# A six-stage transformer kernel: loads on two queues, the order around the router, a split inner tile, and the bias of v

**Profile.** One profiled execution on the slowest core, in us unless ns is written; L12 is line 12 of the kernel. 1 busy time (PEld: TensorE's weight loads), 2 busy tenths in 40 slices (PEclk: granted clock), 3 DMA queues, 4 the chain that ended last, 5 costly groups with the idle time before them and its releaser, 6 DMA issues.

```text
span 202.1 us, 4116 instructions; the slowest of 8 cores (199.7 to 202.1 us)
## 1 busy us (share of the span) xinstructions
PE 192.4 (95%) x1593; PEld 160.3 (79%) x1593; DVE 107.6 (53%) x394; ACT 89.8 (44%) x193; POOL 34.9 (17%) x78
## 2 busy tenths in 40 slices
PE   6879999999999999999899999999989999999994
PEld 4679997887868768788699998798867677688883
DVE  2495855563652661652766557791047941579300
ACT  2454424726657575565422332334247265432430
POOL 6185522022020120220400002131020000203200
PEclk9999999969999999999999999999999999999999
DMA  5999999700000000000000000000000000000000
GB/s 88 297 289 347 332 361 321 264 3 0 3 0 0 2 3 0 0 3 0 0 0 3 2 0 3 0 0 3 0 0 5 0 5 0 3 0 0 3 0 26
DMA packets 3157, 11.96 MB, mean 59 GB/s; under 512 B 449, under 2 KB 961, under 8 KB 2881
## 3 DMA queue, kind: packets, MB, share of 16 engines
q1 hardware_dynamic: 3138, 11.71, 18.3%
HBM read 11.58 MB, written 0.13 MB: 58 GB/s over the span
## 4 chain that ended last, share of the span: by engine, by line
PE 82%; DVE 8%; ACT 3%; DMA 3%; issue 2%; SPq 1%; DVEq 0%
PE ps L335 9%; PE ps L381 8%; PE ps L571 8%; PE ps L583 4%; PE ps L494 4%; PE ps L499 4%; PE ps L370 3%; PE ps L372 3%; PE ps L371 3%; DMA w<-w_in 3%; PE ps L600 2%; PE ps L652 2%; PE ps L425 2%; PE ps L438 2%; PE ps L321 2%; PE ps L341 2%
## 5 line engine op out<-in xcount | busy, mean ns | idle before, releaser
L1295 POOL TENSOR_TENSOR rstd<-mv,mhalf 128x1 f32<-128x1 f32 x28 | 15.0, 549 | 124.5 <-DVE mv L963 124.5
L335 PE MATMUL ps<-ident_b 128*128 128x256 bf16 x225 | 32.1, 284 | 0.0
L335 PEld LDWEIGHTS ps<-ident_b 128*128 128x128 bf16 x225 | 22.3, 103 | 5.9 <-issue 2.5
L806 ACT ACTIVATE wide<-ps 128x512 f32<-128x512 f32 x18 | 10.7, 595 | 22.7 <-PE ps L372 22.0
L381 PE MATMUL ps<-w,wide 128*128 128x128 f32 x144 | 19.2, 277 | 1.2 <-DVE wide L1012 1.2
L370 PE MATMUL ps<-z_high,w_high 128*128 128x256 f32 x64 | 19.4, 304 | 0.0
L381 PEld LDWEIGHTS ps<-w,wide 128*128 128x128 f32 x144 | 17.6, 192 | 1.7 <-DVE wide L1012 1.4
L1012 DVE TENSOR_TENSOR wide<-wide,ps 128x512 f32<-128x512 f32 x18 | 12.3, 685 | 11.4 <-ACT wide L806 10.2
L372 PE MATMUL ps<-z_high,w_low 128*128 128x256 f32 x64 | 18.1, 283 | 0.0
L371 PE MATMUL ps<-z_low,w_high 128*128 128x256 f32 x64 | 18.1, 282 | 0.0
L780 ACT COPY xT<-ps 128x128 f32<-128x128 f32 x26 | 6.9, 266 | 23.0 <-PE ps L321 19.6
(11 more groups left out here) (198 smaller groups left out, 382.1 us busy)
## 6 DMA issues: line engine op xcount, KB each, us to landing
w<-w_in SPq DMA_DIRECT2D x2, 2048.0 KB, 26.0
w<-w_in SPq DMA_DIRECT2D x9, 384.0 KB, 8.6
wb<-wb_in SPq DMA_DIRECT2D x4, 768.0 KB, 14.7
wa<-wa_in SPq DMA_DIRECT2D x1, 256.0 KB, 16.0
rope<-rope_in SPq DMA_DIRECT2D x1, 256.0 KB, 18.0
x<-x_in SPq DMA_DIRECT2D x1, 128.0 KB, 3.1
x_out<-x SPq DMA_DIRECT2D x1, 128.0 KB, 1.8
cols<-cols_in SPq DMA_DIRECT2D x1, 32.0 KB
```

Source lines behind the costliest of these rows:

```text
L335: pe.matmul(ps[:, bank, 0:SPARE_WIDTH].rearrange("p (n c) -> p n c", c=P), ident_b[:], ident_b[:, None, :].broadcast_to([P, SPARE_WIDTH // ...
L806: act.activation(gate[:, e % 2, :], ps[:, UPG[e % 2], :], ACT.Silu).then_inc(silu_done, 1)
L1295: pool.tensor_tensor(rstd[:, t:t + 1], mv[:, t, 1:2], mhalf[:, t:t + 1], ALU.pow).then_inc(root_ready, 1)
```

**Old kernel.**

| what | us |
|---|---|
| median of 3 runs | 203.89 (203.56 to 204.01) |
| the profiled execution's own time | 203.8 |
| its span on the slowest core (core 1) | 202.1 |
| spans of the eight cores | 199.7 to 202.1 |

**Task.**

```python
x = x + 0.5 * L0_ffn(layernorm(x))    # router with top 2 of 8 experts, and one shared expert
x = x + L0_attn(layernorm(x))         # 4 blocks
x = x + 0.5 * L0_ffn(layernorm(x))
x = x + 0.5 * L1_ffn(layernorm(x))    # experts choose tokens
x = x + L1_attn(layernorm(x))         # causal, 16 heads
x = x + 0.5 * L1_ffn(layernorm(x))

def L0_ffn(x):                        # 8 experts of hidden width 256; all are computed
    shared = (silu(x @ sw1) * (x @ sw3)) @ sw2
    rw, sel = top_k(x @ router_w.T + experts_bias, 2)
    cw = (one_hot(sel, 8) * softmax(rw)[..., None]).sum(1)
    return einsum('te,teh,ehd->td', cw, silu(x @ w1) * (x @ w3), w2) + shared

def L0_attn(x):
    for i in range(4):
        ...                           # linear attention: a
        x = ln(a + x, ln1_s[i], ln1_b[i])
        h = gelu(x @ W1[i] + b1[i])   # hidden width 512
        f = gelu(h @ W2[i] + b2[i])
        x = ln(f + x, ln2_s[i], ln2_b[i])
    return x

def L1_attn(x):
    q, k, v = split(x @ W_attn + b_attn, 3)      # 16 heads of 8, rope on q and k
    att = softmax(where(causal, q @ k.T / sqrt(8), -inf))
    return (att @ v) @ W_proj + b_proj
```

**Change tried.**

- The loads of the first expert's weights, of `cols` and of `rows` are issued by ScalarE, ahead of its other work, instead of by SyncE.
- TensorE's wait for `cols` and `rows` stands behind the first up projection, just ahead of the router.
- `best` is cut in two: the logits' difference stays where it was, and the rest (`weights`) comes after the product of expert 1; ScalarE's tanh moves behind the silu of expert 1.
- The addition of 1 to the key and query biases, one operation before, is one for each block.
- In the blocks the first inner up tile is multiplied in two halves of 128 tokens, the first ahead of the transpose of `z1`; the two filler matmuls there go.
- In the causal attention the bias of v is no longer added to v. Each row of `att` sums to 1, so `bv @ W_proj` is added to the output's bias instead: a one-row matmul in block 3, and an addition on VectorE. The products of queries and keys wait for each group of heads by itself.

```diff
 def _(sp):
     sp.dma_start(x[:], ...).then_inc(x_loaded, 16)
-    sp.dma_start(w0[:, 0, :], a["w0"][0]).then_inc(w0_loaded[0], 16)
-    sp.dma_start(cols[:], a["cols"]).then_inc(par_loaded, 16)
-    sp.dma_start(rows[:], a["rows"]).then_inc(par_loaded, 16)
     for e in range(1, EXPERTS0):
...
+act.dma_start(w0[:, 0, :], a["w0"][0]).then_inc(w0_loaded[0], 16)
+act.dma_start(cols[:], a["cols"]).then_inc(par_loaded, 16)
+act.dma_start(rows[:], a["rows"]).then_inc(par_loaded, 16)
 ffn0(0, LN_FFN0)                       # ScalarE
...
                 normal(n)              # TensorE, ffn0
+                up(0)
                 if call == 0:
                     pe.wait_ge(par_loaded, 32)
-                up(0)
                 for t in HALVES:
                     ins = pe.matmul(ps[:, LG0, P + t * EXP:P + (t + 1) * EXP], z[:, half(t)], cols[:, COL_RW:COL_RW + EXP], start=True, stop=True)
...
-                    if e == 0:         # ScalarE, ffn0
+                    if e == 1:
                         act.wait_ge(e21_in, call + 1)
                         act.activation(e21[:], e21[:], ACT.Tanh, scale=0.5).then_inc(e21_ready, 1)
...
                     dve.tensor_tensor(e21[:], mx[:, :, 0], mx[:, :, 1], ALU.subtract).then_inc(e21_in, 1)
+
+                def weights():
                     for t in HALVES:
                         own.did(dve.max_index(ix[:, t, :], mx[:, t, :], lg[:, t, :]))
...
                 product(0)
                 best()
                 product(1)
+                weights()
                 own.wait()
                 for e in range(2, EXPERTS0):
                     add(e - 2)
                     product(e)
-                    if call == 0 and e == 4:
+                    if call == 0 and 3 <= e < 3 + NBLK:
                         dve.wait_ge(par_loaded, 32)
-                        kq = slice(ROW_KQ, ROW_KQ + 2 * P * NBLK)
+                        kq = slice(ROW_KQ + 2 * P * (e - 3), ROW_KQ + 2 * P * (e - 2))
                         dve.tensor_scalar(rows[:, kq], rows[:, kq], 1.0, None, ALU.add).then_inc(rowkq_done, 1)
...
                     pe.wait_ge(z_ready[0], scaled_at(ln1(b)) + 1)    # TensorE, attn0
+
+                    def up(k, cols_of):
+                        return pe.matmul(ps[:, A0_UP[k], cols_of], wb[:, b, 4 * P + k * P:4 * P + (k + 1) * P], z1[:, cols_of], start=True, stop=True)
+
+                    up(0, half(0))
                     turned(z1, 0)
-                    spare_gap(SPARE["attn0_turned"])                 # 2 matmuls
                     pe.wait_ge(z_ready[1], scaled_at(ln1(b)) + 1)
-                    for k in range(FT):
-                        pe.matmul(ps[:, A0_UP[k], 0:SEQ], wb[:, b, 4 * P + k * P:4 * P + (k + 1) * P], z1[:], start=True, stop=True).then_inc(up_ready, 1)
+                    up(0, half(1)).then_inc(up_ready, 1)
+                    for k in range(1, FT):
+                        up(k, slice(0, SEQ)).then_inc(up_ready, 1)
...
                 for k, at in enumerate((ROW_S, ROW_B)):              # TensorE, last_rows, in block 3
-                    ins = pe.matmul(ps[:, A0_WA, half(k)], ones[:, 0:P], rows[:, at:at + P], start=True, stop=True)
-                ins.then_inc(last_ready, 1)
+                    pe.matmul(ps[:, A0_WA, half(k)], ones[:, 0:P], rows[:, at:at + P], start=True, stop=True)
+                pe.matmul(ps[0:1, A0_WA, 2 * P:3 * P], cols[:, COL_BV:COL_BV + 1], wa[:, 3 * P:], start=True, stop=True).then_inc(last_ready, 1)
...
+                bp = rows[:, ROW_BP:ROW_BP + P]                      # VectorE, attn0
+                dve.tensor_tensor(bp, bp, ps[0:1, A0_WA, 2 * P:3 * P], ALU.add).then_inc(rowbp_done, 1)
...
                 pe.wait_ge(stk_done, 4)                              # TensorE, attn1
                 masked((0, 1, 2, 3), cmask, P, HG, 0)
-                pe.wait_ge(stk_done, A1_V + 1)
-                pe.matmul(ps[:, A1_V, 0:SEQ].rearrange("p (n c) -> p n c", c=P), ones[:, 0:P],
-                          rows[:, None, ROW_BV:ROW_BV + P].broadcast_to([1, HT, P]), start=True, stop=False, skip_group_check=True)
-                pe.wait_ge(stk_done, 2 * HG)
-                products(0, ALL, q, k, 0, 0, P, every).then_inc(s_ready, 1)
+                for hg in range(HG):
+                    pe.wait_ge(stk_done, 2 * hg + 2)
+                    ins = products(0, ALL, q, k, 0, 0, P, (hg,), first=hg)
+                ins.then_inc(s_ready, 1)
                 for t in HALVES:
-                    ins = pe.matmul(ps[:, A1_V, half(t)], z[:, half(t)], wa[:, 2 * P:3 * P], start=False, stop=True, skip_group_check=True)
+                    ins = pe.matmul(ps[:, A1_V, half(t)], z[:, half(t)], wa[:, 2 * P:3 * P], start=True, stop=True, skip_group_check=True)
                 ins.then_inc(v_ready, 1)
```

More of the change, by code:

```diff
@@ L65 @@
 COL_BE = COL_LOW + 2
-COL_B1 = COL_BE + EXP
+COL_BV = COL_BE + EXP
+COL_B1 = COL_BV + 1
 NCOL = COL_B1 + NBLK * FT
@@ L72 @@
 ROW_B = ROW_S + P
-ROW_BV = ROW_B + P
-ROW_BP = ROW_BV + P
+ROW_BP = ROW_B + P
 ROW_KQ = ROW_BP + P
@@ L106 @@
          "attn0_inverse": 4, "attn0_norm1_0": 11, "attn0_norm1_1": 10, "attn0_norm1_2": 10, "attn0_norm1_3": 14, "attn0_norm2": 4, "ffn1_norm": 4, "ffn1_rows": 2, "ffn1_columns": 1, "ffn1_softmax": 14, "ffn1_rank": 3,
-         "ffn1_gather": 2, "attn0_scaled1": 4, "attn0_scaled2": 4, "attn0_turned": 2, "attn1_norm": 10, "attn1_columns": 4}
+         "ffn1_gather": 2, "attn0_scaled1": 4, "attn0_scaled2": 4, "attn1_norm": 10, "attn1_columns": 4}
 SPARE_WIDTH = 2 * P
@@ L265, in macaron @@
         qq_done, ksum_done, rowkq_done = sem("qq_done"), sem("ksum_done"), sem("rowkq_done")
-        epsi_done = sem("epsi_done")
+        epsi_done, rowbp_done = sem("epsi_done"), sem("rowbp_done")
         zr_done, val_done = sem("zr_done"), sem("val_done")
@@ L442, in kq @@
                                      skip_group_check=True)
-                pe.wait_ge(rowkq_done, 1)
+                pe.wait_ge(rowkq_done, NBLK)
                 kq_bias(0)
@@ L646, in masked, with products @@
                         pe.matmul(o, ident_b[:], mask[:, None, :].broadcast_to([P, heads, P]), start=True, stop=False, skip_group_check=True)
-                def products(bank, groups, lhs, rhs, lo_a, lo_b, width, hgs, fresh=False):
-                    for k, hg in enumerate(hgs):
+                def products(bank, groups, lhs, rhs, lo_a, lo_b, width, hgs, fresh=False, first=0):
+                    for k, hg in enumerate(hgs, first):
                         for g in groups:
@@ L747, in attn1 @@
                 turn(0)
+                pe.wait_ge(rowbp_done, 1)
                 project_bias(0)
@@ L1395, in _laid_out @@
     cols = cat([a0[n].T for n in COL_NAMES] + [ba[0:2].T, v["L0_ffn_router_w"].T, v["L1_ffn_gate_w"].T, _marks(),
-                np.broadcast_to(v["L0_ffn_experts_bias"][None, :], (P, EXP)), a0["b1"].reshape(NBLK * FT, P).T], 1)
+                np.broadcast_to(v["L0_ffn_experts_bias"][None, :], (P, EXP)), ba[2][:, None], a0["b1"].reshape(NBLK * FT, P).T], 1)
     kq = np.stack([a0["bk"], a0["bq"]], 1)
-    rows = cat([a0["bo"].reshape(-1), a0["b2"].reshape(-1), a0["ln2_s"][-1], a0["ln2_b"][-1], ba[2], v["L1_attn_b_proj"],
+    rows = cat([a0["bo"].reshape(-1), a0["b2"].reshape(-1), a0["ln2_s"][-1], a0["ln2_b"][-1], v["L1_attn_b_proj"],
                 kq.reshape(-1)])[None, :]
```

**Effect.** New time over old: 1.0100, so slower.

The change makes the kernel slower. In 11 executions the median is 206.34 us (205.25 to 207.91), beside 204.11 us (203.56 to 205.43) of the kernel before: ratio 1.0100, 95% interval 1.0068 to 1.0132. The forecast was 202.0 us. The profiled execution took 207.41 us; its slowest core, core 5, spans 205.7 us.

The account below looks back on a forecast made before the run. TensorE, busy for 95% of the span, was taken as the bound. Gains of 0.2 + 0.6 + 0.9 + 0.4 less 0.2 make 1.9 us, from 203.89 to 202.0 us, range 200.9 to 203.1.

Parts of the forecast that it names:

- The loads on two queues: First stage, start: issuing loads from two queues, with the router behind the up projection, gains 0.2 us net.
- the end of a 0.52 us wait: First stage, start: the first up projection no longer waits 0.52 us for the row parameters.
- an earlier second weight load: First stage, start: the second up projection's wait for its weights should end up to 0.5 us earlier.
- x sharing the engines with the first weight tile: First stage, start: a cost set against the gains there, without its own figure; 0.2 us was counted after it.
- The routing weights behind the product of expert 1: First stage, expert 1: TensorE's wait before the down projection goes, part is given back; net gain 0.6 us, first call only.
- chain of about 3.5 us: First stage: VectorE's routing weights, now ahead of the next product, give back an estimated 0.6 us.
- The old wait of 1.24 us: First stage, expert 1: TensorE's 1.24 us wait before the down projection goes once the routing weights follow the product.
- The split inner tile: Inner up projection: half a tile, about 0.25 us, replaces two idle-filling matmuls; four blocks gain about 0.9 us.
- the new one-row product: Block 3: an added matmul, about half of the bias matmul, of which perhaps 0.2 us shows as a cost.
- The causal attention: Bias matmul (0.69 us) goes, three quarters of 0.67 us of products move under VectorE's stacking; gain 0.4 us.
- The sentence on the strongest way to slower: x over 1 us late, routing chain into both calls' next product, lower clock without fillers: about 204.6 us; slower 0.05.

**Why the prediction was wrong.**

The main cause of the measured +1.0% is the first stage, where two parts of the change each cost time, and both had been entered as gains: the first expert's weights, loaded from a second queue, bring x 2.2 us later on the mean core (5.71 against 3.54 us), and the routing weights, moved behind the product of expert 1, hold back the product of expert 2. The rest of the change gains what it should, nearly.

**The loads on two queues: forecast -0.2 us, measured about +1.6 us.** The prediction counted the end of a 0.52 us wait and up to 0.5 us for an earlier second weight load, and entered 0.2 us of that, so that at most 0.8 us was left for x sharing the engines with the first weight tile. That allowance was the first step that failed. Issued together, the 384 KB tile on ScalarE's queue and the 128 KB of x on SyncE's queue took 5.5 and 6.1 us to land on the slowest core, where x had taken 3.1 us. The first statistics started at 4.74 to 6.95 us instead of 3.10 to 3.98 us. Everything else in the program waits for x; the weight tile is needed only 2.6 to 2.9 us after those statistics. With the loads put back as well as the routing weights the ratio was 0.9962 (0.9925 to 0.9999), with the routing weights alone put back 1.0043 (1.0013 to 1.0073): between these two the loads are worth 0.8%, about 1.6 us. The kernel before with nothing but these three loads moved took 206.28 and 206.57 us; the kernel before took 204.11 us, at another time. When only the two small loads (42 KB) went to ScalarE, x was there by 4.03 us on seven of eight cores.

The Trainium skill, page "DMA: Bandwidth & Descriptors", section "Issuing engines are not separate DMA queues", says that loads issued by different engines run on the same 16 DMA engines and interleave, so that a second issuer saves only the time of issuing. The traces agree: the issue of one load takes 0.43 us, and the delay that it bought x is 1 to 3 us. Moving the tile's issue behind the landing of x did not help either: it then took 10.6 us, with the eight tiles of the other queue under way, and the kernel took 212.16 us.

**What a late x costs on TensorE.** After a wait of 3.24 us for x the first up projection took 3.24 us instead of 1.97 us. In the three kernels with a late x (the whole change, the whole change with the routing weights put back, and the kernel before with the loads alone moved) it took 2.56 to 3.75 us on 22 of 24 cores; with x early it took 1.97 us on most. Its instructions follow each other at 0.43 us on these cores, for some or all of the eight, and at 0.22 us on the others. This is the pace of the lower clock: in the kernel that holds ScalarE's loads back until x has landed TensorE waited 6.8 us or more for the tile, its instructions came at the same 0.43 us, and the granted clock there was 0.5 (1.2 GHz) on six of eight cores. Of the 22 cores four show a mean granted clock of 0.54 to 0.71 in that stretch; the other 18 list 1.00 (2.4 GHz) at the same pace, and why they do stays open. The length of the wait for x does not settle it alone: in the whole change one core was slow after 1.04 us, and another was not after 1.16 us. The prediction had no term for it.

**The routing weights behind the product of expert 1: forecast -0.6 us, measured about +1.2 us.** The part that the prediction saw happened: the product of expert 1 no longer waits. It also said that the chain of about 3.5 us (VectorE's small operations from the search for the best two experts to their weights), now ahead of the product of expert 2, would give 0.6 us back. That estimate is the second step that failed, in size. In the whole change TensorE waits for the product of expert 2 on all eight cores, 0.71 to 1.45 us. The old wait of 1.24 us was itself a bad core's: over the eight cores of before the wait at that place was 1.2 us on two, 0.2 us on two and none on four. So there was 0.35 us to gain on the mean core, not 1.24 us, and 0.89 us came in its place. With the loads back on one queue and the weights in their new place the chain ran from 13.54 to 17.95 us on one core and TensorE waited 1.80 us (3.0 us on another); on three of eight cores the granted clock was then 0.5 for about 3.4 us. Putting the routing weights back took the whole change from a ratio of 1.0100 (1.0068 to 1.0132) to 1.0043 (1.0013 to 1.0073), about 1.2 us; the two intervals just overlap. With the loads on one queue, the kernel with the weights in the new place took 204.88 to 206.78 us and the one with them in the old place 202.9 to 204.65 us.

The chain is long because of GpSimd. A cast of four elements per partition took 1.69 us while GpSimd made the low part of a weight tile and filled `tie` behind it, and 0.17 us where it fell between two such operations; two comparisons took 1.75 us and 0.26 us. The chain of 3.5 us that the prediction priced was a bad core's too. On six of the eight cores of before, as on core 4, it took 1.50 us:

```profile
10.60 1.17 DVE L1023 TENSOR_TENSOR e<-mx 128x2 f32<-128x2 f32 x1
...
11.69 0.08 DVE L1025 MATCH_VALUE_LOAD ix<-mx,lg 128x8 f32 x1
...
12.09 0.17 DVE L1027 CAST ixf<-ix 128x4 f32<-128x4 uint32 x1
...
13.02 0.17 DVE L1038 TENSOR_TENSOR cw<-oh 128x16 f32<-128x16 f32 x1
```

There the subtraction ahead of it (1.17 us) ends with GpSimd's operation, and the chain runs in the gap up to the next. In the old place the chain took 1.50 to 1.52 us on 27 of 32 cores (four kernels), in the new place 2.2 to 5.5 us on all 40 (five kernels). Behind the product it falls among GpSimd's operations for a reason of order: the product waits for the silu of expert 1, and ScalarE goes on from that silu to the high part of a weight tile, for which GpSimd then makes the low part. In the whole change, on core 5, that low part starts at 15.56 us and the chain at 15.68 us.

The Trainium skill, page "SBUF — State Buffer", section "Who interferes with whom", says that VectorE and GpSimd share a port pair as an exclusive lock: a cast can take the pair, and then whichever of the two engines issues second waits for the other's whole instruction; an operation with two inputs in SBUF contends with a GpSimd instruction that reads SBUF. The traces agree with 1.69 us against 0.17 us and 1.75 us against 0.26 us, though that cast outlasted the first of GpSimd's operations by 0.5 us. Moving GpSimd's work, with the chain left in its new place, was not tested.

**The split inner tile: forecast -0.9 us with +0.2 us for the new one-row product, measured -0.5 us together.** The mechanism was right: blocks 1 and 2 are 0.20 us shorter each (15.87 to 15.67 us). The half tile was priced at 0.25 us from pipelined busy time, a little too high (four would make 1.0 us, and 0.9 us was entered), and the one-row product shows in full in block 3 (what follows starts 0.31 us after it), not 0.2 us. Without a lowered clock the blocks take 68.3 instead of 68.8 us on every core.

**The causal attention: forecast -0.4 us, measured -0.33 us** (24.51 to 24.18 us on every core). The products were hidden and the bias gone, as said. The 0.4 us was not worked out from the two prices beside it, 0.69 us for the bias and 0.50 us for the products, so its closeness is in part luck.

**The sum.** Blocks, attention and the second expert stage give -0.9 us in the traces, and the kernel that keeps only them and the late wait for the parameters has a ratio of 0.9962, -0.8 us. With +1.6 us for the loads and +1.2 us for the routing weights that makes the +2.0 us measured; these are the steps from one ratio to the next, so that they add up is no proof. Taken in the other order they come out otherwise: with the routing weights in their new place, putting the loads back moved the time only from 206.34 us to between 204.88 and 206.78 us (three executions). In the traces, over the mean of the eight cores, the first stage does add up: it ends at 31.14 us with both put back, 31.85 us with the loads moved, 32.09 and 32.26 us with the weights moved (two traces) and 32.84 us with both.

The sentence on the strongest way to slower, 204.6 us, named x more than 1 us late, the routing chain in the next product in both calls, and a lower clock in the blocks for want of the fillers. The first two made more than that by themselves, and the chain did so in the first call alone: the second expert stage was no longer than before (49.96 and 49.98 us). The third is not settled. A lower clock in the blocks cost a core 0.9 to 1.4 us; in the traces of after four cores of eight show one, and in that of before, with the fillers, two. With the loads and the routing weights both put back, and without the fillers, it is three.

What stays open: in the trace of the kernel with the loads and the routing weights both put back the first stage ends 0.8 us later on the mean core than in the trace of before (31.14 and 30.33 us). The place is the second up projection. The first one starts earlier, at 6.57 against 7.03 us on the mean core, now that it doesn't wait for the row parameters, but the load for the second lands at 8.88 against 8.34 us, and TensorE waits 1.37 us for those weights instead of 0.45 us. So the end of the first wait, entered as a gain, only lengthened the next. On three cores the granted clock was 0.5 after that wait. Why the load lands later was not tried; the two traces were taken at different times.

**What to carry to other kernels.**

A load that starts everything should not share its start with a large load on another queue: look up which transfer is needed first, keep what is needed next right behind it on the same queue, and put on another queue only what is small. Before a chain of small VectorE operations is moved off one product, look at what it will stand in front of and what GpSimd does in those microseconds; its length is that of its neighbours. And a wait or a duration that shows in the slowest core's rows should be looked up on all cores before it is entered in a sum: here the 1.24 us were 0.35 us on the mean core, and the 3.5 us were 1.5 us on most.

**What the runs showed that was not expected.**

A tile of 384 KB, issued on a second queue about 2 us after eight like it had begun to be issued on the first, needed 10.6 us to land, and the up projection that needs it began at 13.2 to 14.5 us; with the tile on the first queue, right behind x, that projection began at 5.9 to 7.6 us. A short wait of TensorE can be followed by a stretch at the lower clock, and sometimes is not: on one core, after 1.80 us of waiting, the granted clock was 0.5 from 19.8 to 23.3 us, while in two other kernels none followed waits of 1.6 to 1.8 us at the same place, on nine cores.
